# Fused attention: queries and keys projected one unit of eight heads earlier, values cleared at the start of the stage

### What is the reference?

```
x = x + 0.5 * ffn0(layernorm(x))        # attention (unmasked) + 8 experts
x = x + attn0(layernorm(x))             # attention (causal)
x = x + 0.5 * ffn0(layernorm(x))        # attention (unmasked) + 8 experts
x = x + 0.5 * ffn1(layernorm(x))        # 8 experts, top 2
x = x + attn1(layernorm(x))             # decay scan
x = x + 0.5 * ffn1(layernorm(x))

# attention, per sequence and head:
scores = einsum('bhtd,bhsd->bhts', q, k) / sqrt(8)
scores = where(mask, scores, -inf)      # causal stage only
o = softmax(scores) @ v;  y = concat_heads(o) @ Wo
```

### What does the change do?

Every step that prepares a batch (normalising, transposing, projecting queries and keys, splitting, storing, loading) moves one unit earlier. The fourth batch's projection and split move ahead of the loop. The values buffer is cleared before the first normalisation instead of after the third. In the loop, the output projection and its addition also move one unit earlier, and in the causal stage the products with the values come one head later.

```diff
+    VALUES_AT, TURN_AT = (2, 6) if causal else (1, 5)
 # GpSimd
+                g.memset(vals.rearrange("p u t j c -> p (u t j c)"), 0.0).then_inc(s["blank"], 1)
...
                 for c in range(EARLY):
                     scale(c)
                     ...
-                g.memset(vals.rearrange("p u t j c -> p (u t j c)"), 0.0).then_inc(s["blank"], 1)
...
-                for c in range(EARLY + 1):
-                    add_row(c)
-                split(0)
-                split(1)
+                norm(EARLY)
+                split(0)
+                norm(EARLY + 1)
+                split(1)
+                for c in range(EARLY + 2):
+                    add_row(c)
 # GpSimd, in the loop
-                        if even and c + 1 < B:
+                        if not even and c + 2 < B:
-                                scale(c + 1)
+                                scale(c + 2)
 ...
-                        if not even and c < B and j == 4:
+                        if even and EARLY < c < B and j == 3:
                             low(c)
 # SyncE, in the loop
-                    if n % 2 == 1 and c < B:
-                        store(c)
-                    if n % 2 == 0 and EARLY <= c - 1 < B:
-                        load(c - 1)
+                    if n % 2 == 0 and c < B:
+                        store(c)
+                    if n % 2 == 1 and c < B:
+                        load(c)
 # TensorE, ahead of the loop
                 for g in range(LEAD):
+                    if g == OH + 2:
+                        turn_tokens(EARLY)
+                    if g == 2 * OH + 2:
+                        project_qk(EARLY)
-                turn_tokens(EARLY)
 # TensorE, in the loop
-                        if j == 1 and n >= 1:
+                        if j == VALUES_AT and n >= 1:
                             values(n - 1, 1)
-                        if j == 3 and even and c < B:
-                            project_qk(c)
-                        if j == 3 and not even and c < B:
+                        if j == VALUES_AT + 2 and even and c < B:
                             project_v(c)
+                        if j == VALUES_AT + 2 and not even and c + 1 < B:
+                            project_qk(c + 1)
-                            if even and n >= 4:
-                                project((n - 4) // 2)
-                            if not even and c + 1 < B:
-                                turn_tokens(c + 1)
+                            if not even and n >= 3:
+                                project((n - 3) // 2)
+                        if j == TURN_AT and even and c + 1 < B:
+                            turn_tokens(c + 1)
 # ScalarE, ahead of the loop (in the loop its copies follow TensorE)
+                copy_tokens(EARLY)
                 copy_shift(0)
-                copy_tokens(EARLY)
+                copy_qk(EARLY)
                 copy_shift(1)
 # VectorE
                 for g in range(LEAD):
                     maximum(g)
+                whole_split(EARLY)
 ...
-                        if j == 7 and even and causal and c < B:
-                            remain(c)
+                        if j == 7 and not even and causal and c + 1 < B:
+                            remain(c + 1)
```

More of the change, by code:

```diff
@@ L581, in mask @@
                         .then_inc(s["masked"], 1)
+                g.memset(vals.rearrange("p u t j c -> p (u t j c)"), 0.0).then_inc(s["blank"], 1)
+                pool.wait_ge(s["blank"], 1)
+                g.memset(vals[:, :, :, :, D].rearrange("p u t j -> p (u t) j"), 1.0).then_inc(s["blank"], 1)
+                g.memset(vals[:, :, :, :, WIDE + D].rearrange("p u t j -> p (u t) j"), 1.0).then_inc(s["blank"], 1)
                 for c in range(EARLY):
@@ L587, in _, with norm @@
                         scale_again(c)
-                g.memset(vals.rearrange("p u t j c -> p (u t j c)"), 0.0).then_inc(s["blank"], 1)
[L589 to L595, removed]
-                for c in range(EARLY + 1):
+                def norm(c):
+                    scale(c)
+                    move(c)
+                    if twice:
+                        scale_again(c)
+                norm(EARLY)
[3 more added lines that the diff above has]
+                for c in range(EARLY + 2):
                     add_row(c)
-                split(0)
-                split(1)
                 for n in range(NO):
@@ L606, in _ @@
                             split(n + 2)
-                        if even and c + 1 < B:
+                        if not even and c + 2 < B:
                             if j == 3:
-                                scale(c + 1)
+                                scale(c + 2)
                             if j == 4:
-                                move(c + 1)
+                                move(c + 2)
                             if j == 5 and twice:
-                                scale_again(c + 1)
-                        if even and not causal and c < B:
+                                scale_again(c + 2)
+                        if not even and not causal and c + 1 < B:
                             if j == 6:
-                                top(c)
-                                remain(c)
+                                top(c + 1)
+                                remain(c + 1)
                             if j == 7:
-                                middle(c)
-                        if not even and c < B and j == 4:
+                                middle(c + 1)
+                        if even and EARLY < c < B and j == 3:
                             low(c)
-                        if not even and c + 1 < B and j == 6:
+                        if even and n > 0 and c + 1 < B and j == 6:
                             add_row(c + 1)
@@ L753, in turn_heads @@
                     wait_past(pe, s["ot"], n // 2)
-                    wait_past(pe, s["added"], (n - 1) // 2 if n == NO - 1 else 0)
                     for qt in range(2):
@@ L799, in _ @@
                             col_scores(n, j, part)
-                        if j == 1 and not even and n >= 3:
+                        if j == VALUES_AT and not even and n >= 3:
                             turn_all((n - 3) // 2)
-                        if j == 1 and n >= 1:
+                        if j == VALUES_AT and n >= 1:
                             values(n - 1, 1)
-                        if j == 3 and even and c < B:
-                            project_qk(c)
-                        if j == 3 and not even and c < B:
+                        if j == VALUES_AT + 2 and even and c < B:
                             project_v(c)
+                        if j == VALUES_AT + 2 and not even and c + 1 < B:
+                            project_qk(c + 1)
                         if j == 5:
@@ L819, in _ @@
                 values(NO - 1, 1)
-                pe.wait_ge(s["otok"], NO - 1)
-                project(B - 2)
                 turn_heads(NO - 1)
@@ L896, in _ @@
                         exponential(n, j)
-                        if j == 1 and not even and causal and c < B:
+                        if j == 1 and even and causal and EARLY < c < B:
                             middle(c)
-                        if j == 2 and n >= 1:
+                        if j == VALUES_AT + 1 and n >= 1:
                             copy_values(n - 1)
-                        if j == 4 and even and c < B:
-                            copy_qk(c)
-                        if j == 4 and not even and c < B:
+                        if j == VALUES_AT + 3 and even and c < B:
                             copy_v(c)
-                        if j == 1 and not even and n >= 3:
+                        if j == VALUES_AT + 3 and not even and c + 1 < B:
+                            copy_qk(c + 1)
+                        if j == VALUES_AT and not even and n >= 3:
                             copy_heads((n - 3) // 2)
@@ L908, in _ @@
                             copy_shift(n + 2)
-                        if j == 6 and even and causal and c < B:
-                            top(c)
-                        if j == 6 and not even and c + 1 < B:
+                        if j == 6 and not even and causal and c + 1 < B:
+                            top(c + 1)
+                        if j == TURN_AT + 1 and even and c + 1 < B:
                             copy_tokens(c + 1)
@@ L988, in _ @@
                             maximum(g)
-                        if j == 6 and even and n >= 4:
-                            add((n - 4) // 2)
+                        if j == 6 and not even and n >= 3:
+                            add((n - 3) // 2)
                         if j == 6 and n >= 1:
@@ L994, in _ @@
                             normalise(n - 1)
-                        if j == 7 and even and causal and c < B:
-                            remain(c)
-                add(B - 2)
+                        if j == 7 and not even and causal and c + 1 < B:
```

(1 more changed line is left out.)

### Where does the old version spend its time?

The page is one execution under the profiler, slowest core; times in us unless marked ns, Lnnn a source line. Parts: engine busy times, 40 slices in busy tenths (PEclk is TensorE's granted clock), DMA queues, the critical chain, the costliest instruction groups (busy, mean ns, idle before and its releaser), DMA issues. The chain is left out here.

```text
span 1858.3 us, 37654 instructions
## 1 busy us (share of the span) xinstructions
PE 1427.1 (77%) x12111; PEld 953.6 (51%) x12111; DVE 1126.3 (61%) x3361; ACT 930.8 (50%) x2174; POOL 808.2 (43%) x1167
## 2 busy tenths in 40 slices
PE   2699986696777887599997697669999376499991
PEld 1244443464344443244443364359898143489991
DVE  3778874246566664777874244376666573856663
ACT  0277775341566655277775232117676242077770
POOL 1344531302455654345430302047777353367771
PEclk9999998896788778599998698589999586799996
DMA  7555550003445451546550001001111301011115
GB/s 207 103 105 121 117 110 2 1 0 71 85 88 105 87 97 26 104 95 114 121 119 5 0 1 29 17 10 47 48 50 44 91 1 46 0 44 48 51 50 141
DMA packets 209635, 120.89 MB, mean 65 GB/s; under 512 B 19450, under 2 KB 203912, under 8 KB 209452
## 3 DMA queue, kind: packets, MB, share of 16 engines
q1 hardware_dynamic: 190620, 94.41, 24.4%
q0 software_dynamic: 9216, 17.85, 3.6%
q10 hardware_dynamic: 9616, 6.34, 1.2%
HBM read 65.12 MB, written 53.48 MB: 64 GB/s over the span
## 5 line engine op out<-in xcount | busy, mean ns | idle before, releaser
L862 ACT ACTIVATE arena<-ps 128x512 f32<-128x512 f32 (+1 forms) x768 | 411.5, 562 | 218.1 <-PE ps L719 215.3
L949 DVE TENSOR_REDUCE arena<-ps 128x2 f32<-128x512 f32 x512 | 326.8, 679 | 102.7 <-PE ps L705 96.8
L705 PE MATMUL ps<-arena 48*128 48x256 bf16 (+1 forms) x1536 | 274.9, 294 | 76.6 <-DMA arena<-qk_rows 73.6
L719 PE MATMUL ps<-arena 50*128 50x256 bf16 (+1 forms) x1536 | 259.5, 284 | 46.5 <-ACT arena L862 31.2
L705 PEld LDWEIGHTS ps<-arena 48*128 48x128 bf16 x1536 | 118.9, 101 | 204.6 <-DMA arena<-qk_rows 88.8
L743 PE MATMUL ps<-arena 128*25 128x256 f32 (+1 forms) x3072 | 209.6, 396 | 0.8 <-POOL arena L580 0.8
L945 DVE CUSTOM_DVE_ANT_0 arena<-ps,maskb 128x128 bf16<-128x128 f32 (+1 forms) x512 | 151.7, 350 | 94.3 <-PE ps L705 93.6
L1606 POOL DMA_INDIRECT results<-arena x144 | 148.2, 1029 | 59.4 <-issue 38.4
L1596 POOL DMA_INDIRECT arena<-normed,arena x144 | 146.5, 1017 | 54.5 <-issue 36.0
L580 POOL TENSOR_SCALAR_AFFINE_SELECT arena<-arena 128x256 f32<-128x256 f32 x256 | 104.4, 416 | 118.2 <-ACT arena L862 117.5
L1485 PE MATMUL ps<-arena 128*128 128x128 f32 x1152 | 152.4, 275 | 0.0
(11 more groups left out here) (258 smaller groups left out, 2852.5 us busy)
## 6 DMA issues: line engine op xcount, KB each, us to landing
arena<-qk_rows SPq DMA_DIRECT2D x192, 192.0 KB, 4.7
qk_rows<-arena SPq DMA_DIRECT2D x96, 192.0 KB, 2.4
qk_rows<-arena SPq DMA_DIRECT2D x96, 128.0 KB, 2.3
arena<-results SPq DMA_DIRECT2D x16, 512.0 KB, 7.3
qk_rows<-arena SPq DMA_DIRECT2D x96, 64.0 KB, 1.9
normed<-arena SPq DMA_DIRECT2D x16, 256.0 KB, 2.3
arena<-arena SPq DMA_DIRECT2D x192, 4.0 KB
arena<-normed,arena POOLq DMA_INDIRECT x144, 2.6
```

The source lines that it names most:

```text
L705: ins = t.matmul(row_bank(g)[:, rows_at[qt][0]:rows_at[qt][1]], qr[k, c % RB, pair, qt * P:(qt + 1) * P], kr[k, c % RB, pair, keys], start ...
L719: ins = t.matmul(col_bank(n, j)[:, cols_at[kt][0]:cols_at[kt][1]], kr[k, c % RB, pair, kt * P:(kt + 1) * P], qr[k, c % RB, pair, queries], ...
L862: a.activation(probs[:, j // QH, j % QH, 0:w], col_bank(n, j)[:, 0:w], ACT.Exp, scale=SCALE)\
L949: last = v.tensor_reduce(to, row_bank(g).rearrange("p (q k) -> p q k", q=2), AX.X, ALU.max)
```

### How long did it take before?

| what | value |
|---|---|
| median of three runs | 1869.11 us (1859.25 to 1876.54) |
| profiled execution | 1859.97 us, span 1858.3 us |
| busy, TensorE matmul / VectorE / ScalarE / GpSimd | 77% / 61% / 50% / 43% |
| granted TensorE clock, mean | 0.862 |

### What did the forecast say?

TensorE bounds the attention stages: nearly full unmasked, waiting for late loads at a lower clock masked. Masked waits 44, clock 10, unmasked waits 15, less 3 for longer starts, make 66 us: 1869 - 66 = 1803 us, range 1768 to 1838.

### Faster or slower?

Faster: a run takes 4.8% less time than it did.

| | before | changed |
|---|---|---|
| median of four runs each | 1864.18 us | 1778.35 us |
| profiled execution | 1859.97 us, span 1858.3 us | 1780.82 us, span 1779.1 us |
| mean granted clock | 0.862 | 0.871 |

The ratio is 0.9522, 95% interval 0.945 to 0.9594. The medians differ by 85.8 us, the two profiled spans by 79.2 us, which is what the two traces can explain.

A forecast was written before the change was run, and what follows sets the result against it.

The forecast's parts named there:

- the causal stage's waits for loads: Masked attention stage: TensorE's waits for late loads, 31.5 us per 180 over some 250 us, go almost wholly, about 44 us.
- a little clock: Masked stage: without gaps the clock rises toward 1.00, but VectorE, 13 to 14 of 20 us busy, limits it: 10 us.
- the unmasked stages' waits: Two unmasked stages: about 13 and 10 us of waits, of which 15 us come back; other small waits fill part.
- longer starts: Ahead of each stage's loop: the fourth batch's projection, copies and split cost some 3 us; clearing values early costs nothing.
- The mechanism: Attention stages: the load is late for the first row scores; one unit more room, some 7 and 8 us, removes the waits.
- the short room: Between a batch's projection and its first row scores: issue, storing, landing and loading back take longer than this room.

### Why was the prediction right, and which terms were off?

The forecast was 1803 us, 66 us below the 1869.11 us known then, made of the causal stage's waits for loads (44 us), a little clock (10 us), the unmasked stages' waits (15 us) and longer starts (-3 us). It came out at 1778.35 us against 1864.18: 85.8 us off by the medians and 79.2 us between the profiles. The mechanism was the one forecast. Of the 79.2 us, 72.0 us were won between the first and last column scores of the stages, 4.4 us at their starts and 2.3 us at their ends, which the forecast left out; why the medians differ by 6.6 us more no trace shows. The forecast came as near as it did partly by luck, because in the causal stage two errors in size cancel.

**The main cause.** Each batch's queries and keys go through DRAM, and their load landed after TensorE had reached the first row scores that need them. In the causal stage of the kernel before that cost 13 waits, 41.8 us of matmul idle time, and kept the clock at 0.80. With the load one unit of eight heads earlier there is none, and the stage takes 203.7 us for 259.6. With the changed kernel's causal loads alone issued late, a little later than before the change, the stage took 292.7 us and the kernel 1866.1 us, for 1853.19 us of the kernel before beside it; with the unmasked loads alone late, 1901.79 us. In the kernel before, one moved operation of GpSimd, which lets the load go out earlier, won 50.5 us in this stage, where the whole change won 55.9 us. With the new places of the values' products undone instead, the ratio to before was 0.9546, for 0.9522 with them, so these made no part of the gain.

**Causal waits, forecast 44 us: the waits right, their return too large.** They were 41.8 us of idle matmuls and all went. TensorE's whole idle time in that stage fell by only 33.0 us, since small waits for ScalarE and VectorE fill some of it.

**The clock, forecast 10 us: too small by half.** The step was that the clock would rise without gaps, but that VectorE, 13 to 14 of 20 us busy, would limit what that gives. The same 2277 matmuls took 22.9 us less. VectorE went to 17.9 of 20 us busy, and TensorE with 18.1 of 20 us still fitted beside it. So the stage's forecast of 54 us met 55.9 us with 33.0 us for 44 and 22.9 us for 10.

The granted clock shows what a gap costs: in the kernel with late unmasked loads it is 1.00 before a wait of 3.26 us, 0.53 and 0.62 in the two stretches of 4 us from about its end on, then 1.00 again. Waits of 3.2 us on average put an unmasked stage at 0.85, waits of 4.5 us the causal one at 0.76. The unmasked stages before, with 5 and 7 waits of at most 1.7 us, ran at 0.98 and 0.97. These figures are mixes of the engine's two levels, 0.50 (1.2 GHz) and 1.00 (2.4 GHz). So transfers that came 41.8 us late in sum cost 55.9 us.

The Trainium skill, "TensorE: Matmul & The Clock Gate", section "HAM oscillation — how this bites in real kernels", describes such a loop, in which each wait for a transfer lets the clock fall and the next piece of work starts slow. The trace agrees, with 0.53 behind the wait.

**Unmasked stages, forecast 15 us: right in sum.** They gave 9.5 and 6.6 us. The forecast counted some 23 us of waits, read from the weight loads, of which 15 would come back. The two stages held 10.1 us of matmul waits for loads; their idle time fell by 10.2 us, and the other 5.9 us are shorter matmul time.

**Starts, forecast 3 us longer: wrong, they got shorter.** The idea was that clearing the values early costs nothing and gains nothing, and that the fourth batch's extra work shows. From the first normalised tokens to the first column score the stages took 41.5, 39.8 and 41.0 us before, and 40.4, 38.4 and 39.1 us after, 4.4 us less in sum. What was missed is that GpSimd's clearing held VectorE up: a cast of 128x512 took 2.80 us while it ran and 0.43 us without. With the clearing put back late, the cast took 2.81 us again and the starts took 42.5, 39.5 and 41.1 us, in one run.

**The reason for the short room: only half read.** The prediction said that issue, storing, landing and loading back take longer than the room between projection and row scores. In the causal stage much of the delay was a ring in GpSimd's order. Queries and keys are split into three parts, and the store waits for the third. GpSimd made that part behind masks of heads whose scores waited for the late load, 6.4 us after its input was ready (567.43 to 573.79 us). With that one operation moved ahead of three masks and the projection left alone, the stage took 209.1 us and the kernel 1807.25 us against 1858.18, and the waits fell from 3.2 to 0.9 us on average. In the unmasked stages, where GpSimd has no masks, they had been 0.6 to 1.1 us. The change under test leaves no such wait between the first and last column score of any stage. It does so by the longer room, and it also lets the third part pass one mask, which no run separates.

What stays open is why the stretches between the attention stages, whose code is unchanged, took 12.3 us more and 12.9 us less in the two profiles. In the first of them the clock was 0.76 for 0.85; the cause was not tested.

### What carries over to other kernels?

When an engine waits a few us for a transfer in every round, follow the transfer back to the operation that released it and look at what stands ahead of that operation in its engine's order: if those depend on the transfer of the round before, the lateness feeds itself, and moving one small operation may win most of what a deeper pipeline does. Count such a wait of TensorE as the gap plus the slow matmuls behind it, read from the granted clock in stretches of a few us. When moving a preparation step earlier, check that its transfer is issued earlier too: here early preparation with a late load left the kernel at 1866.1 us, no faster than before.

### What did the runs show of the hardware?

- VectorE's cast of 128x512 from f32 to bf16 took 2.80 us beside GpSimd's memset of 128x3200 f32 (2.76 us), and 0.43 us alone: it ended 0.28 us after the memset. The Trainium skill, "SBUF — State Buffer", section "Who interferes with whom", says that casts of VectorE can take a port pair that it shares with GpSimd, and that the second to issue blocks until the first is done. The trace agrees: the cast began at 46.94 us, inside the memset (46.70 to 49.46 us), and ended at 49.74 us.
- Behind each of the 13 waits of 2.9 to 3.7 us in an unmasked stage with late loads, TensorE's granted clock, 1.00 before the wait, fell to between 0.50 and 0.56 in a stretch of 2 us and was back at 1.00 within 4 to 10 us. A stage with five waits of at most 1.7 us stood at 0.98 in the mean, although the clock fell to 0.50 behind one of them, of 1.70 us.
